# Query up-projection weights in 128 and 64 rows, in one fused attention kernel

## The chip, the cores and the metric

The kernel runs on one core of one Trainium2 chip. The metric is device time in microseconds (us), from the start of the program to its end; lower is better.

## What is computed

A two-layer perceiver on 128 tokens of width 512: each layer has a cross attention to 12544 context rows, a self attention (the first one with a state-space block behind it) and a feed-forward part. The change touches only the query side of the first cross attention:

```python
H, HD = (16, 128)
KVC, QC, R = (128, 192, 64)
kv_c = kv @ W_kvc
q_c = q @ W_dq                                     # 128 x 512 by 512 x 192
q_nope = (q_c @ W_uq).reshape(b, lq, H, HD)        # 192 x 2048
q_rope = (q_c @ W_qr).reshape(b, lq, H, R)         # 192 x 1024
k_nope = (kv_c @ W_uk).reshape(b, lk, H, HD)
...
scores = (einsum(q_nope, k_nope) + einsum(rope(q_rope), rope(k_rope))) * scale
good = (k_ids <= qs) & (k_ids >= qs - LOOKBACK)    # 9 context rows for each token
```

The latent has 192 features. TensorE sums over at most 128 rows, so every product with `W_uq` or `W_qr` is made of two.

## The kernel before, in words

All engines run programs written out by hand. Each has its own queue, in order, and they meet at semaphores: `pe_s`, `act_s` and `dve_s` count the steps of TensorE (PE), ScalarE (ACT) and VectorE (DVE), and `L[...]` are the semaphores of loads. A group such as `l0x_a` counts 16 for every transfer in it, and a wait for 32 means that both of its transfers have landed.

SyncE (SP) issues all loads of the first stage one behind the other, with no wait between them (lines 300 to 325): tokens, constants, segment numbers, then `dq` (`W_dq`), `uq` (`W_uq` as two blocks of 96 rows side by side, so 96 partitions of 16 KB), `qr` (`W_qr` in the same form, each head doubled to 128 columns for the rotation), `uk`, `kr`, `kvc`, `uv`, `wv`, three tiles of context, `wo` and `cols`. Meanwhile GpSimd (POOL) gathers nine context rows (L498) and nine rows of the rotation table (L502) for each token with indirect DMAs, as soon as DVE has made the indices (L1385).

TensorE goes through the first stage in this order. It turns the normalised tokens (`turn_x`, L550). It waits for `l0x_a`, that is for `dq` and `uq` (L603), and makes the latent in two halves of 96 rows (L608, `q_latent0`); DVE copies it to SBUF (L1387, `qc0`). Then come 16 heads of `q_nope0`, each of two products over 96 rows (L616), and after a wait for `qr` and `uk` (L618) 16 heads of `q_rope0` in the same way (L623). `q_abs0` multiplies by `uk` (L631, 128 rows). DVE (L1356, L1393, L1398) and ACT (L1094) empty the PSUM banks. Behind that TensorE waits for the gathered rows and turns them (L550, `g0` to `g8`), projects them (L654, `kvc`) and goes on with scores, softmax and output.

An fp32 product of TensorE shows in the trace as two passes (two LDWEIGHTS and two MATMUL records): 32 products of L616 are 64 passes.

Wherever TensorE would wait in the first layer, `fill(n)` puts n products of another piece of work, the value projection of the second layer's context (L594, split in three products of high and low parts). ACT makes the high part (`wv_h`, `fill_h`), POOL the low part (`wv_l` at L512, `fill_l` at L508).

The addresses of `dq`, `uq` and `qr` stand in `L0X_W` (L60). Later tensors of the stage (`kcT`, `kr`, `krm` and others in `L0X_T`) lie over the same space.

Of the kernel before, what the change touches and what calls it, by code (L numbers as in the profile page):

```python
# [31 lines left out]
P = 128  # L32
D = 512
KC = D // P
H = 16
# [21 lines left out]
NEG = 1.0e30  # L57

L0X_W = dict(dq=0, uq=768, qr=4864, uk=8960, kr=11008, kvc=11136, uv=11648, wo=13696)  # L60
L0X_T = dict(g=21888, gT=26496, g2=31104, qn=32256, qr=34304, qa=36352,
             kcT=768, kcb=8320, kr=1920, krT=3072, krm=4864, vm=6016, vneg=7168,
             kb=26496, s=32256, pT=21888, ocT=23936, ohT=28288)
# [69 lines left out]
def build(nc, A, out):  # L133
    with ExitStack() as st:
# [27 lines left out]
        xT = sb("xT", [P, KC, P])  # L162
        cst = sb("cst", [P, 721])
        ones = sb("ones", [P, P])
        cols = sb("cols", [P, 204])
# [7 lines left out]
        pk = st.enter_context(nc.psum_tensor("pk", [P, 8, 512], F32))  # L173
# [9 lines left out]
        def R(off, *shape, rows=P):  # L183
            n = 1
            for s in shape:
                n *= s
            v = big[0:rows, off:off + n]
            if len(shape) == 1:
                return v
            names = "abcd"[:len(shape)]  # L190
            return v.rearrange(f"p ({' '.join(names)}) -> p {' '.join(names)}",
                               **dict(zip(names, shape)))

        rows0 = R(L0A_W["rows"], 4 * D)
# [22 lines left out]
        gathered = sem("gathered")  # L217
        gathered2 = sem("gathered2")
        loads = {n: sem("ld_" + n) for n in (
            "x cst seg l0x_a l0x_b l0x_c l0x_d l0x_o cols rows0 wv l0a_a l0a_b l0a_c l0a_d l0a_o w1 w2 w3 l1x_wq l1x_wp l1x_k "  # L220
            "ctx0 ctx1 l1a_q l1a_k l1a_o router shared shared_d").split()}
        gate_up_in = [sem(f"ld_gate_up{s}") for s in range(SLOTS)]
        down_in = [sem(f"ld_down{s}") for s in range(SLOTS)]
# [74 lines left out]
        L = loads  # L298
# [4 lines left out]
        def _(sp):  # L303
            def load(dst, name, group):
                sp.dma_start(dst, A[name]).then_inc(L[group], 16)
# [3 lines left out]
            sp.dma_start(seg_i[:, 0:1], A["seg"].rearrange("a t -> t a")).then_inc(L["seg"], 16)  # L309
            sp.dma_start(seg_i[:, 1:1 + P], A["seg"].broadcast_to([P, P])).then_inc(L["seg"], 16)  # L310
            w = L0X_W
            load(R(w["dq"], 768), "dq", "l0x_a")
            load(R(w["uq"], 4096, rows=96), "uq", "l0x_a")
            load(R(w["qr"], 4096, rows=96), "qr", "l0x_b")
            load(R(w["uk"], 2048), "uk", "l0x_b")
            load(R(w["kr"], 128), "kr", "l0x_c")
            load(R(w["kvc"], 512), "kvc", "l0x_c")
# [15 lines left out]
            w = L0A_W  # L333
# [21 lines left out]
            w = L1X_W  # L355
# [58 lines left out]
            w = L1A_W  # L414
# [35 lines left out]
            w = MOE_W  # L450
# [95 lines left out]
        def _(pe):  # L546
            mm = nc.tensor.matmul
# [28 lines left out]
            def bank4(b, h, rows=P, n=P):  # L576
                return pk[0:rows, b + h // 4, (h % 4) * n:(h % 4 + 1) * n]
# [22 lines left out]
            w, t = L0X_W, L0X_T  # L600
            pe.wait_ge(L["cst"], 16)
            turn_x(0, 0)
            pe.wait_ge(L["l0x_a"], 32)  # L603
            pe.wait_ge(*dve_s["xT0"])
            wdq = R(w["dq"], KC, 192)
            for h in range(2):
                for c in range(KC):
                    m = mm(pk[0:96, 1, h * P:(h + 1) * P], wdq[:, c, h * 96:(h + 1) * 96], xT[:, c, :],  # L608
                           start=(c == 0), stop=(c == KC - 1))
            m.then_inc(*pe_s.done("q_latent0"))  # L610
            pe.wait_ge(*dve_s["qc0"])
            qc = R(w["dq"], 2, P, rows=96)
            wuq = R(w["uq"], 2, 2048, rows=96)
            for h in range(H):
                for c in range(2):
                    m = mm(bank4(2, h), wuq[:, c, h * P:(h + 1) * P], qc[:, c, :], start=(c == 0), stop=(c == 1))  # L616
            m.then_inc(*pe_s.done("q_nope0"))
            pe.wait_ge(L["l0x_b"], 32)  # L618
            wqr = R(w["qr"], 2, 2048, rows=96)
            for h in range(H):  # L620
                b = (6 + h // 4) % 8
                for c in range(2):
                    m = mm(pk[:, b, (h % 4) * P:(h % 4 + 1) * P], wqr[:, c, h * P:(h + 1) * P], qc[:, c, :],  # L623
                           start=(c == 0), stop=(c == 1))
            m.then_inc(*pe_s.done("q_rope0"))
            pe.wait_ge(*dve_s["qn0"])
            pe.wait_ge(*act_s["qn0"])
            wuk = R(w["uk"], H, P)
            qn = R(t["qn"], H, P)
            for h in range(H):  # L630
                m = mm(bank4(2, h), wuk[:, h, :], qn[:, h, :], start=True, stop=True)  # L631
# [5 lines left out]
            for j in range(WIN):  # L637
# [6 lines left out]
                for c in range(KC):  # L644
                    m = turn(pk[:, (6 + j) % 8, c * P:(c + 1) * P], g[:, j, c * P:(c + 1) * P])
# [6 lines left out]
            for j in range(3):  # L652
                for c in range(KC):
                    m = mm(pk[:, j, 0:384], wkvc[:, c, :], gT[:, 3 * j:3 * j + 3, c, :],  # L654
                           start=(c == 0), stop=(c == KC - 1))
# [5 lines left out]
            for j in range(WIN):  # L661
                m = mm(pk[:, 3 + j // 3, (j % 3) * P:(j % 3 + 1) * P], kcT[:, j, :], R(w["kr"], P), start=True, stop=True)
# [3 lines left out]
            kr = R(t["kr"], WIN, P)  # L666
            for j in range(WIN):
                m = turn(pk[:, j // 3, (j % 3) * P:(j % 3 + 1) * P], kr[:, j, :])
            m.then_inc(*pe_s.done("krT"))
            for b in range(NB):  # L670
                m = turn(bank4(3, b, rows=WK), R(t["kcb"], NB, WK)[:, b, :])
# [5 lines left out]
            qa, qr, krT = R(t["qa"], NB, P), R(t["qr"], NB, P), R(t["krT"], WIN, P)  # L677
            for b in range(NB):
                o = pk[:, b // 4, (b % 4) * WK:(b % 4 + 1) * WK]
                mm(o, qa[:, b, :], kcT[:, :, b * TB:(b + 1) * TB], start=True, stop=False)  # L680
                m = mm(o, qr[:, b, :], krT[:, :, b * TB:(b + 1) * TB], start=False, stop=True)
# [4 lines left out]
            for b in range(NB):  # L686
                m = turn(bank4(0, b, rows=WK), pr[:, b, :])
# [6 lines left out]
            for b in range(NB):  # L694
                if b == 12:
                    pe.wait_ge(fill_copied, 7)
                m = mm(bank4(4, b), kb[:, b, :], pT[:, b, :], start=True, stop=True)
# [5 lines left out]
            for h in range(H):  # L703
                m = mm(bank4(0, h), wuv[:, h, :], ocT[:, h, :], start=True, stop=True)
# [8 lines left out]
            w, t = L0A_W, L0A_T  # L713
# [20 lines left out]
            for h in range(8):  # L734
                r = 64 * (h % 2)
                m = mm(pk[:, h % 2, (h // 2) * P:(h // 2 + 1) * P], qk[r:r + 64, h // 2, :],
                       qk[r:r + 64, 4 + h // 2, :], start=True, stop=True)
# [4 lines left out]
            for h in range(8):  # L742
                m = turn(bank4(0, h), pr[:, h, :])
# [5 lines left out]
            for h in range(8):  # L749
                r = 64 * (h % 2)  # L750
                m = mm(pk[r:r + 64, 2, (h // 2) * P:(h // 2 + 1) * P], v[:, h * 64:(h + 1) * 64],
                       pT[:, (h % 2) * 4 + h // 2, :], start=True, stop=True)
# [22 lines left out]
            for c in range(DC):  # L775
                m = mm(pk[:, 4, 0:P], xp[:, c, 0:P], uc[:, c, :], start=(c == 0), stop=(c == DC - 1))
            m.then_inc(*pe_s.done("dt2"))
            for c in range(DC):
                m = mm(pk[0:32, 5, 0:P], xp[:, c, P:160], uc[:, c, :], start=(c == 0), stop=(c == DC - 1))
# [7 lines left out]
            for s in range(NS):  # L787
                m = mm(bank4(0, s), ident[0:32, s:s + 1].broadcast_to([32, P]), bcT, start=True, stop=True)
# [3 lines left out]
            for s in range(NS):  # L792
                m = mm(bank4(4, s), ident[0:32, NS + s:NS + s + 1].broadcast_to([32, P]), bcT, start=True, stop=True)
# [4 lines left out]
            for c in range(DC):  # L798
# [4 lines left out]
                for s in range(NS):  # L803
                    m = mm(pk[:, c // 4, (c % 4) * P:(c % 4 + 1) * P], ident, hc[:, s, :],  # L804
                           start=(s == 0), stop=(s == NS - 1))
# [532 lines left out]
        def _(dve):  # L1338
            V = nc.vector
# [8 lines left out]
            def step(ins, name):  # L1348

                ins.then_inc(*dve_s.done(name))  # L1350
                dve.wait_ge(*dve_s[name])
# [32 lines left out]
            link(V.tensor_scalar(sc[:, 9:10], sc[:, 8:9], -8.0, 0.0, ALU.add, ALU.max))  # L1384
            step(V.tensor_scalar(idx[:, :], jrow, sc[:, 9:10], None, ALU.add), "idx")  # L1385
            dve.wait_ge(*pe_s["q_latent0"])
            step(V.tensor_copy(R(w["dq"], 2 * P, rows=96), pk[0:96, 1, 0:2 * P]), "qc0")  # L1387
            two("q_nope0", t["qn"], 2, key="qn0")
            dve.wait_ge(*pe_s["q_rope0"])
            qr = R(t["qr"], NB, H, TB)  # L1390
# [437 lines left out]
def _chunks(a, p=P):  # L1828

    k, n = a.shape  # L1830
    return np.ascontiguousarray(a.reshape(k // p, p, n).transpose(1, 0, 2)).reshape(p, -1)

def _swapped(a):

    return np.concatenate([a, a[..., 32:], a[..., :32]], axis=-1)
# [89 lines left out]
```

## Time and profile before

| | us |
|---|---|
| median of 3 runs | 1421.61 |
| the 3 runs | 1415.89, 1421.61, 1423.73 |
| the profiled execution, its own time | 1417.26 |
| its span, first to last instruction | 1415.4 |
| PE busy | 1284.5 (91%) |
| DVE busy | 757.3 (54%) |
| ACT busy | 511.6 (36%) |
| POOL busy | 248.5 (18%) |

Times in the profile count from the start of the span, which is 1.9 us shorter than the execution's time. A MATMUL record's length includes the time that the data takes through the array, and the next one starts before it ends; the pace of TensorE is read from starts, or from a group's whole length over its count.
### The profile page before, as it was taken

The page shows a single profiled execution, that of the slowest core. Times are in us where ns is not written, and L with a number is a line of the kernel's source. Part 1 is how long each engine was busy: PE and PEld are TensorE (multiplying, and loading weights), DVE is VectorE, ACT ScalarE, POOL GpSimd, SP SyncE. Part 2 cuts the span into 40 slices and gives each one's busy share as a digit, 9 for nine tenths or more (in the row PEclk, how much of TensorE's full clock was granted, in tenths as well). Part 3 has the DMA queues.
Part 4 walks back from the last instruction along what each step waited for, and adds up shares of the span by engine and source line. Part 5 has one row for each costly group of instructions (what it writes and reads, how often), then busy time and mean ns, then how long its engine had stood idle before and what let it go on. Part 6 is the DMA issues. An engine that isn't in the chain of part 4 may idle for free.

```text
span 1415.4 us, 26980 instructions
## 1 busy us (share of the span) xinstructions
PE 1284.5 (91%) x12218; PEld 945.4 (67%) x12218; DVE 757.3 (54%) x571; ACT 511.6 (36%) x707; POOL 248.5 (18%) x114
## 2 busy tenths in 40 slices
PE   5999999999999999999999999889989996868765
PEld 5876798887766666667776775677778784855211
DVE  1533778996336665543333335378979994243100
ACT  0220554775223222222322221367768781012000
POOL 5320316554312332221211210000000000000000
PEclk9999989999999999999999999999999996879988
DMA  9577535333333333414223322686666552352895
GB/s 273 218 294 304 186 127 170 120 123 131 141 119 119 119 119 136 149 74 160 108 89 146 122 75 89 252 342 254 246 239 216 214 174 86 143 222 89 325 418 244
DMA packets 51650, 253.93 MB, mean 179 GB/s; under 512 B 6208, under 2 KB 7744, under 8 KB 29072
## 3 DMA queue, kind: packets, MB, share of 16 engines
q1 hardware_dynamic: 44480, 238.24, 45.5%
q10 hardware_dynamic: 6048, 11.01, 2.4%
q0 software_dynamic: 1008, 2.95, 0.6%
q8 instruction: 96, 1.57, 0.5%
q14 instruction: 18, 0.15, 0.0%
HBM read 200.54 MB, written 51.64 MB: 178 GB/s over the span
## 4 chain that ended last, share of the span: by engine, by line
PE 72%; DVE 13%; issue 8%; DMA 5%; SPq 1%; ACT 1%; POOL 0%; DVEq 0%; POOLq 0%; ACTq 0%
PE pk L847 18%; PE pk L594 9%; PE pk L857 9%; PE pk L868 7%; DVE big L1661 6%; PE pk L896 5%; PE pk L884 4%; PE pk L563 3%; PE pk L571 3%; DMA big<-in_moe 3%; PE pk L804 2%; DVE big L1640 2%; PE pk L879 2%; PE pk L1052 2%; PE pk L550 1%
## 5 line engine op out<-in xcount | busy, mean ns | idle before, releaser
L1640 DVE TENSOR_REDUCE big<-pk 128x4 f32<-128x2048 f32 (+1 forms) x100 | 224.9, 2249 | 265.8 <-PE pk L868 265.6
L1094 ACT ACTIVATE big<-pk 128x512 f32<-128x512 f32 (+5 forms) x136 | 81.2, 608 | 439.9 <-PE pk L857 143.3
L1661 DVE TENSOR_TENSOR big<-big 128x2048 f32<-128x2048 f32 x97 | 222.3, 2292 | 32.7 <-ACT big L1273 17.0
L1257 ACT ACTIVATE big<-pk,cols 128x512 f32<-128x512 f32 (+1 forms) x100 | 67.9, 679 | 249.9 <-PE pk L847 249.9
L508 POOL TENSOR_TENSOR fill_l<-big,fill_h 128x512 fp32r<-128x512 f32 x56 | 105.1, 1882 | 155.1 <-ACT fill_h L1094 155.1
L1273 ACT ACTIVATE big<-pk 128x1536 f32<-128x1536 f32 (+2 forms) x98 | 123.8, 1264 | 0.0
L868 PE MATMUL pk<-big 32*128 32x512 f32 (+1 forms) x800 | 112.9, 633 | 7.4 <-DVE big L1640 7.4
L896 PE MATMUL pk<-big 128*32 128x128 f32 x3136 | 110.8, 278 | 8.0 <-issue 6.4
L884 PEld LDWEIGHTS pk<-big 32*128 32x128 f32 x3136 | 107.5, 189 | 13.8 <-issue 10.1
L884 PE MATMUL pk<-big 32*128 32x128 f32 x3136 | 108.1, 272 | 9.1 <-issue 9.1
L896 PEld LDWEIGHTS pk<-big 128*32 128x32 f32 x3136 | 82.0, 110 | 22.7 <-issue 10.1
L538 POOL TENSOR_TENSOR ctx_l_a<-big,ctx_h_a 128x2048 fp32r<-128x2048 f32 (+1 forms) x13 | 57.4, 4414 | 217.8 <-ACT ctx_h_a L1247 217.8
L594 PE MATMUL pk<-wv_h,fill_h 128*128 128x512 f32 x224 | 91.1, 407 | 0.0
L594 PE MATMUL pk<-wv_h,fill_l 128*128 128x512 f32 x224 | 89.4, 399 | 0.0
L594 PE MATMUL pk<-wv_l,fill_h 128*128 128x512 f32 x224 | 88.9, 397 | 0.0
L491 POOL TENSOR_TENSOR rstd<-var,mhalf 128x1 f32<-128x1 f32 (+1 forms) x8 | 4.6, 570 | 477.5 <-DVE var L1680 329.5
L538 POOL TENSOR_TENSOR ctx_l_b<-big,ctx_h_b 128x2048 fp32r<-128x2048 f32 x12 | 55.0, 4580 | 170.5 <-ACT ctx_h_b L1247 170.5
L847 PE MATMUL pk<-ctx_h_a,wk_h 128*128 128x512 f32 (+1 forms) x208 | 82.6, 397 | 1.4 <-DVE big L1627 1.4
L1271 ACT ACTIVATE big<-pk 128x512 f32<-128x512 f32 x98 | 58.7, 599 | 63.9 <-PE pk L884 51.3
L847 PE MATMUL pk<-ctx_h_a,wk_l 128*128 128x512 f32 (+1 forms) x208 | 79.5, 382 | 0.0
L847 PE MATMUL pk<-ctx_l_a,wk_h 128*128 128x512 f32 (+1 forms) x208 | 79.2, 381 | 0.0
L847 PE MATMUL pk<-ctx_h_b,wk_h 128*128 128x512 f32 x192 | 78.3, 408 | 0.9 <-DVE big L1633 0.9
(309 smaller groups left out, 2120.1 us busy)
## 6 DMA issues: line engine op xcount, KB each, us to landing
big<-in_moe SPq DMA_DIRECT2D x32, 1024.0 KB, 15.9
big<-in_ctxT SPq DMA_DIRECT2D x24, 1024.0 KB, 6.9
k_spill<-big SPq DMA_DIRECT2D x24, 1024.0 KB, 4.6
big<-k_spill SPq DMA_DIRECT2D x24, 1024.0 KB, 5.0
big<-v_spill SPq DMA_DIRECT2D x24, 1024.0 KB, 5.3
big<-in_moe SPq DMA_DIRECT2D x32, 512.0 KB, 17.8
v_spill<-big SPq DMA_DIRECT2D x10, 1024.0 KB, 4.8
v_spill<-big SPq DMA_DIRECT2D x36, 256.0 KB, 3.4
```

The source lines that it names most:

```text
L508: nc.gpsimd.tensor_tensor(fill_l[i % 3][:, :, :], fill_raw[i % 3], fill_h[i % 3][:, :, :].bitcast(F32), ALU.subtract).then_inc(fill_split, 1)
L538: nc.gpsimd.tensor_tensor(ctx_l[b % 2][:, 0:nt], ctx_raw[b % 2][:, 0:nt], ctx_h[b % 2][:, 0:nt].bitcast(F32), ALU.subtract).then_inc(ctx_s ...
L594: m = mm(pk[:, fill_bank(i), :], x[i % 3][:, k // 3, :], a[:, k // 3, :], start=(k == 0), stop=(k == 3 * KC - 1), skip_group_check=True)
L847: m = mm(pk[:, 4 + i % 4, 0:n], a[:, c, gs], x[b % 2][:, 0:nt, c, :], start=(c == 0 and j == 0), stop=(c == KC - 1 and j == 2))
L857: m = mm(pk[:, 4 + i % 4, :], x[b % 2][:, kt, c, :], a[:, c, :], start=(c == 0 and j == 0), stop=(c == KC - 1 and j == 2))
L868: m = mm(pk[:, j, 0:n], qT[r, g, :], k_new[b % 2][r, g, 0:n], start=True, stop=True)
L884: m = mm(pk[:, (4 * T + j) % 7, g * P:(g + 1) * P], k_old[b % 2][r, g, kt * P:(kt + 1) * P], qT[r, g, :], start=False, stop=(g == 3), skip ...
L896: m = mm(pk[32 * j:32 * j + 32, 7, g * P:(g + 1) * P], v_old[b % 2][:, kt, 32 * h:32 * h + 32], p_T[T % 2][:, j, g * P:(g + 1) * P], start ...
L1094: return nc.scalar.activation(dst, src, ACT.Copy)
L1273: m = nc.scalar.activation(p_T[T % 2][:, 1:1 + n, :], pk[:, b1:b1 + n, :], ACT.Exp, scale=scale)
L1640: V.tensor_reduce(peak[:, b, 4 * g:4 * g + 4], pk[:, 0:4, 0:KEYS[b]], AX, ALU.max).then_inc(max_done, 1)
L1661: V.tensor_tensor(p_sum, p_sum, p_T[T % 2], ALU.add).then_inc(added, 1)
```

## The change

`dq` gets 64 doubled columns: its columns 128 to 191 stand twice, so each row has 4 times 256 numbers (512 KB in place of 384 KB). The first product of the latent then gives 128 rows (features 0 to 127), the second gives features 128 to 191 twice, on partitions 0 to 63 and again on 64 to 127. The first 128 rows of `W_uq` and `W_qr` are loaded as `uq` and `qr` (128 partitions of 8 KB, 1 MB each); their last 64 rows are stacked in one new tensor `qb`, those of `W_uq` on partitions 0 to 63 and those of `W_qr` on 64 to 127 (1 MB). In each projection all 16 products over 128 rows come first, then all 16 over 64 rows, which add to the same PSUM. The number of products and their columns stay as they were. The loads signal apart: `dq` alone (`l0x_q`), `uq` with `qb` (`l0x_a`), `qr` (`l0x_r`), `uk` (`l0x_b`).

```diff
-L0X_W = dict(dq=0, uq=768, qr=4864, uk=8960, kr=11008, ...)
+L0X_W = dict(dq=0, uq=1024, qb=3072, qr=5120, uk=8960, kr=11008, ...)
...
-            load(R(w["dq"], 768), "dq", "l0x_a")
-            load(R(w["uq"], 4096, rows=96), "uq", "l0x_a")
-            load(R(w["qr"], 4096, rows=96), "qr", "l0x_b")
+            load(R(w["dq"], 1024), "dq", "l0x_q")
+            load(R(w["uq"], 2048), "uq", "l0x_a")
+            load(R(w["qb"], 2048), "qb", "l0x_a")
+            load(R(w["qr"], 2048), "qr", "l0x_r")
             load(R(w["uk"], 2048), "uk", "l0x_b")
...
-            pe.wait_ge(L["l0x_a"], 32)
+            pe.wait_ge(L["l0x_q"], 16)
             pe.wait_ge(*dve_s["xT0"])
-            wdq = R(w["dq"], KC, 192)
+            wdq = R(w["dq"], KC, 2 * P)
             for h in range(2):
                 for c in range(KC):
-                    m = mm(pk[0:96, 1, h * P:(h + 1) * P], wdq[:, c, h * 96:(h + 1) * 96], xT[:, c, :],
+                    m = mm(pk[:, 1, h * P:(h + 1) * P], wdq[:, c, h * P:(h + 1) * P], xT[:, c, :],
                            start=(c == 0), stop=(c == KC - 1))
             m.then_inc(*pe_s.done("q_latent0"))
             pe.wait_ge(*dve_s["qc0"])
-            qc = R(w["dq"], 2, P, rows=96)
-            wuq = R(w["uq"], 2, 2048, rows=96)
+            pe.wait_ge(L["l0x_a"], 32)
+            qc = R(w["dq"], 2, P)
+            wuq, wqb = R(w["uq"], H, P), R(w["qb"], H, P)
+
+            def rope_bank(h):
+                return pk[:, (6 + h // 4) % 8, (h % 4) * P:(h % 4 + 1) * P]
+
             for h in range(H):
-                for c in range(2):
-                    m = mm(bank4(2, h), wuq[:, c, h * P:(h + 1) * P], qc[:, c, :], start=(c == 0), stop=(c == 1))
+                mm(bank4(2, h), wuq[:, h, :], qc[:, 0, :], start=(h % 4 == 0), stop=False, skip_group_check=True)
+            for h in range(H):
+                m = mm(bank4(2, h), wqb[0:64, h, :], qc[0:64, 1, :], start=False, stop=True, skip_group_check=True)
             m.then_inc(*pe_s.done("q_nope0"))
-            pe.wait_ge(L["l0x_b"], 32)
-            wqr = R(w["qr"], 2, 2048, rows=96)
+            pe.wait_ge(L["l0x_r"], 16)
+            wqr = R(w["qr"], H, P)
             for h in range(H):
-                b = (6 + h // 4) % 8
-                for c in range(2):
-                    m = mm(pk[:, b, (h % 4) * P:(h % 4 + 1) * P], wqr[:, c, h * P:(h + 1) * P], qc[:, c, :],
-                           start=(c == 0), stop=(c == 1))
+                mm(rope_bank(h), wqr[:, h, :], qc[:, 0, :], start=(h % 4 == 0), stop=False, skip_group_check=True)
+            for h in range(H):
+                m = mm(rope_bank(h), wqb[64:128, h, :], qc[64:128, 1, :], start=False, stop=True, skip_group_check=True)
             m.then_inc(*pe_s.done("q_rope0"))
+            pe.wait_ge(L["l0x_b"], 16)
             pe.wait_ge(*dve_s["qn0"])
             pe.wait_ge(*act_s["qn0"])
...
-            step(V.tensor_copy(R(w["dq"], 2 * P, rows=96), pk[0:96, 1, 0:2 * P]), "qc0")
+            step(V.tensor_copy(R(w["dq"], 2 * P), pk[:, 1, 0:2 * P]), "qc0")
...
-    a["dq"] = _chunks(I[p + "dq"])
-    a["uq"] = _chunks(I[p + "uq"], 96)
-    a["qr"] = _chunks(_swapped(I[p + "qr"].reshape(192, H, 64)).reshape(192, -1), 96)
+    dq, uq = I[p + "dq"], I[p + "uq"]
+    qr = _swapped(I[p + "qr"].reshape(192, H, 64)).reshape(192, -1)
+    a["dq"] = _chunks(cc([dq, dq[:, P:]], axis=1))
+    a["uq"], a["qr"] = uq[:P], qr[:P]
+    a["qb"] = cc([uq[P:], qr[P:]])
```

## Rows read from the trace of the kernel before

**Rows 1.** The page: the span, busy time by engine, the chain's shares.

```profile
span 1415.4 us, 26980 instructions
PE 1284.5 (91%) x12218; PEld 945.4 (67%) x12218; DVE 757.3 (54%) x571; ACT 511.6 (36%) x707; POOL 248.5 (18%) x114
...
PE 72%; DVE 13%; issue 8%; DMA 5%; SPq 1%; ACT 1%; POOL 0%; DVEq 0%; POOLq 0%; ACTq 0%
```

**Rows 2.** The chain of waits, first 110 us: start, length, what.

```profile
3.06 14.30 DMA big<-in_uq
17.41 3.74 PE pk L608 x16
21.24 0.43 DVE big L1387
21.71 9.78 PE pk L616 x64
31.49 7.15 PE pk L623 x64
38.64 3.59 PE pk L631 x32
...
47.33 7.98 PE pk L654 x24
```

**Rows 3.** DMA issues of the first 60 us: size, us from issue to landing.

```profile
big<-in_uq SPq DMA_DIRECT2D x1, 1536.0 KB, 14.3
big<-in_qr SPq DMA_DIRECT2D x1, 1536.0 KB, 21.4
big<-in_uk SPq DMA_DIRECT2D x1, 1024.0 KB, 24.6
...
big<-in_wv SPq DMA_DIRECT2D x1, 1024.0 KB, 31.7
...
big<-in_dq SPq DMA_DIRECT2D x1, 384.0 KB, 8.1
```

**Rows 4.** Timeline of the SP queue: when it issued three of them.

```profile
2.58 0.43 SPq L305 DMA_DIRECT2D big<-in_dq  x1
3.06 0.43 SPq L305 DMA_DIRECT2D big<-in_uq  x1
3.53 0.43 SPq L305 DMA_DIRECT2D big<-in_qr  x1
```

**Rows 5.** Stretches: length, busy time of PE to POOL, clock, DMA share, GB/s.

```profile
6.50:10.70 4.20, 0.67 (x4) 0.27 (x2) 1.23 (x4) 0.00 (x0) 0.95 (x1) 1.00 1.07 271
10.70:17.40 6.70, 0.00 (x0) 0.00 (x0) 0.00 (x0) 0.00 (x0) 4.94 (x6) 1.00 1.00 241
17.40:24.00 6.60, 6.01 (x26) 5.67 (x27) 0.42 (x1) 0.00 (x0) 5.01 (x6) 1.00 0.97 240
24.00:31.90 7.90, 7.90 (x61) 7.90 (x61) 0.30 (x1) 0.37 (x1) 6.07 (x7) 1.00 1.02 387
39.30:52.00 12.70, 11.51 (x78) 9.45 (x77) 11.34 (x21) 6.82 (x10) 8.28 (x4) 1.00 0.99 404
```

**Rows 6.** Stretches inside L616, with its passes in the PE count.

```profile
22.00:26.00 4.00, 4.00 (x20) 4.00 (x20) 0.00 (x0) 0.00 (x0) 2.98 (x4) 1.00 0.97 295
27.00:31.00 4.00, 4.00 (x39) 4.00 (x38) 0.00 (x0) 0.00 (x0) 2.97 (x4) 1.00 1.05 399
```

**Rows 7.** Timeline of PE where products over 128 rows give way to 32.

```profile
198.61 0.61 PE L563 MATMUL pk<-big 128*128 128x128 f32 x4
199.15 1.04 PE L788 MATMUL pk<-xn,cst 32*128 32x128 f32 x7
```

**Rows 8.** Groups of PE instructions by form: count, busy us, mean ns.

```profile
L788 PE MATMUL pk<-xn,cst 32*128 32x128 f32 x32 | 3.8, 273 | 0.0
L631 PE MATMUL pk<-big 128*128 128x128 f32 x32 | 3.7, 275 | 0.0
```

**Rows 9.** The gathers (L498): issue times and us from issue to landing.

```profile
L498 POOL DMA_INDIRECT big<-in_ctx,idx x9: 942/946/1156, 9.8 to 20.0; - x9
DMA to landing us min/median/max: 13.7/14.8/17.0
```

**Rows 10.** Timeline of all engines behind `q_abs0`.

```profile
39.29 1.91 ACT L1094 ACTIVATE wv_h<-big 128x2048 fp32r<-128x2048 f32 x1 [6.74 <-DMA big<-in_wv]
41.28 4.55 POOL L512 TENSOR_TENSOR wv_l<-big,wv_h 128x2048 fp32r<-128x2048 f32 x1 [9.15 <-ACT wv_h L1094]
42.05 4.09 PE L550 MATMUL pk<-cst,big 128*128 128x128 f32 x36
42.25 1.58 ACT L1094 ACTIVATE big<-pk 128x512 f32<-128x512 f32 x3 [1.05 <-PE pk L631]
```

**Rows 11.** Two stretches of a later stage, one at the low clock.

```profile
204.20:214.40 10.20, 10.20 (x36) 8.72 (x35) 7.93 (x4) 8.14 (x6) 0.00 (x0) 0.50 0.01 2
```

More of the change, by code:

```diff
@@ L57 @@
 NEG = 1.0e30
-L0X_W = dict(dq=0, uq=768, qr=4864, uk=8960, kr=11008, kvc=11136, uv=11648, wo=13696)
+L0X_W = dict(dq=0, uq=1024, qb=3072, qr=5120, uk=8960, kr=11008, kvc=11136, uv=11648, wo=13696)
 L0X_T = dict(g=21888, gT=26496, g2=31104, qn=32256, qr=34304, qa=36352,
@@ L219, in build @@
         loads = {n: sem("ld_" + n) for n in (
-            "x cst seg l0x_a l0x_b l0x_c l0x_d l0x_o cols rows0 wv l0a_a l0a_b l0a_c l0a_d l0a_o w1 w2 w3 l1x_wq l1x_wp l1x_k "
+            "x cst seg l0x_q l0x_a l0x_r l0x_b l0x_c l0x_d l0x_o cols rows0 wv l0a_a l0a_b l0a_c l0a_d l0a_o w1 w2 w3 l1x_wq l1x_wp l1x_k "
             "ctx0 ctx1 l1a_q l1a_k l1a_o router shared shared_d").split()}
```

## Prediction, made before the changed kernel was run

> **What bounds the kernel now.** I read the page first: PE is busy 91% of the span and has 72% of the chain that ended last [rows 1]. So time is won only where PE stands idle on the chain, or where its work shrinks. The chain of the first 110 us shows the one large idle piece in reach of this change [rows 2]: it runs through the transfer of `uq` from its issue at 3.06 for 14.30 us, to 17.4, and only then starts the latent (L608). From there PE, DVE and PE again follow without a gap until the gathered rows are projected at 47.33. Everything behind hangs on steps of that chain and not on a time of its own; so what q_nope (L616, start 21.71) is moved by, the end is moved by, unless some load or gather with a time of its own comes in between.
>
> The DMA issues and the SP queue give the landings [rows 3, 4]: `dq` 2.58 + 8.1 = 10.7, `uq` 3.06 + 14.3 = 17.4, `qr` 3.53 + 21.4 = 24.9, `uk` about 28.6, `wv` about 39.3. The latent needs only `dq`, which lay there 6.7 us before it was used. The stretches then show the second thing [rows 5]: the DMA engines are busy all the time (share about 1.0) but move 241 and 240 GB/s from 10.7 to 24.0, while the 96-partition transfers `uq` and `qr` are under way, and 387 and 404 GB/s afterwards, when all transfers have 128 partitions. From `dq`'s landing to `uq`'s, 1536 KB (1.57 MB) took 6.7 us.
>
> **The change part by part.**
>
> *The latent starts on `dq` alone.* `dq` grows by 128 KB (0.13 MB); at 271 GB/s, the rate of 6.5 to 10.7 [rows 5], that is 0.5 us, so it lands at about 11.1 (10.5 if less crowding by its neighbours helps it, 11.3 if not). The 16 passes took 3.74 us and the copy with its signals brought L616 4.3 us behind the start of L608 (21.71 - 17.41) [rows 2]. They moved 128 columns of tokens against 96 columns of weights and now 128; L631, with 128 by 128, has the same pace at full speed as the 96-row forms (3.59 us for 32 passes and 7.15 for 64, 0.112 us each) [rows 2], so I take nothing for it. q_nope could start at 11.2 + 4.3 = 15.5 as far as the latent goes. The DVE copy goes from 96 to 128 partitions of the same 256 columns: nothing.
>
> *The new wait for `uq` and `qb`.* Together they are 2 MB (2.10 MB) where `uq` was 1.57 MB. If 128 partitions bring the rate of the later stretches, 2.10 / 0.404 = 5.2 us behind `dq`: landing at 16.3. If they bring nothing, 2.10 / 0.241 = 8.7 us: landing at 19.8. I take the first, since the low rate begins and ends with the 96-partition transfers, and the rows of 387 and 404 have gathers or other queues beside them too; the other end stays for the range. Queued behind this wait on PE is all the rest of the stage; DVE and ACT (the two copies of q_nope) wait for that, nothing else does. So q_nope starts at 16.3 instead of 21.71: 5.4 us earlier. The latent's 15.5 lies just ahead of it and is cover, not cost.
>
> The Trainium skill (SBUF — State Buffer, Door 1: The DMA port swizzle) says that partitions 0 to 63 reach only half of SBUF's 16 DMA ports, the other half serving 64 to 127. By it 96 partitions load half of the ports with 64 rows and half with 32, so they take the time of 128 and run at three quarters of the full rate. The trace shows 241 against 404, which is 0.6: it agrees in direction and is worse in size. By the rule alone the new rate would be 241 x 4/3 = 321 GB/s, the landing 11.1 + 6.5 = 17.6, and the shift 4.1 us.
>
> *The products.* There are as many as before, 64 passes for each projection. Forms over 32 rows in one row group run as fast as those over 128: 3.8 us for 32 passes (L788) beside 3.7 (L631) [rows 8]. So 64 rows cost as much as 96, with no gain, since all of a group use the same rows of the array. What is new is four changes between 128 and 64 rows: inside q_nope, into q_rope, inside it, and into q_abs. The nearest row goes from 128 to 32 [rows 7]: the four passes of L563 in 0.61 us start 0.112 apart, so the last of them starts at 198.95 and L788 0.20 later; L788's first seven passes take 1.04 us where 6 x 0.112 + 0.27 = 0.94 would do. That is 0.09 + 0.10 = 0.19 us for a change. Four of them cost 0.8 us (bounds: 0, if they hide in the pipeline, to 1.4, if one at the low pace costs twice). The Trainium skill (TensorEngine Tiling (Array Packing), Key Properties) says that a change of tiling mode drains TensorE; that is why these are worth counting, and heads done one by one would have had some 60 of them.
>
> *TensorE's pace at the start.* PE made 20 passes in 22 to 26 and 39 in 27 to 31 [rows 6]: 0.2 against 0.103 us, which are the two levels, 1.2 and 2.4 GHz, though the column prints 1.00 for both. It rose some 5 us into the unbroken run of L616, and L616 took 9.78 us against 7.15 for L623 [rows 2], so the low level costs 2.6 us there. In the new kernel L616's run is again preceded by the latent and a short gap (about 1 us where it was 0.6), so I leave those 2.6 us as they are, with 0.9 us either way for where in the run the rise falls.
>
> *The loads behind.* `qr` no longer takes 1.57 MB at 240 but 1.05 MB at about 400, beside the gathers: it lands before 22, and q_rope wants it at about 26. The two weights and their new third go from 3.15 MB at 240 (13.1 us) to 3.15 MB at 404 (7.8 us), so all later landings come 5.3 - 0.5 = 4.8 us earlier. SP issues one transfer more (0.43 us [rows 4]), ahead of a queue that is 20 us behind: nothing. The waits with a time of their own are two. The nine gathers landed at 20.0 + 17.0 = 37.0 at the latest [rows 9], and PE wants them at 42.05 [rows 10], in future at 37.4: even if they gained nothing they would just be there. `wv` landed at 39.3; ACT makes `wv_h` of it in 1.91 us, and only then copies q_abs, at 42.25 [rows 10]. With `wv` at 34.5 this lies 2.8 us clear; with `wv` at its old time ACT would be free at 41.2, where it is wanted at 37.6, and about 3 us of the gain would wait there. POOL's `wv_l` ended at 45.83 [rows 10], 9 us before its first use; it is cover enough.
>
> *Sum.* 5.4 - 0.8 = 4.6 us. The profiled execution took 1417.3, so 1412.7 by its own measure. It lies 4.3 below the median of the three runs, and the mean of all four is 1419.6. I forecast the median of the new kernel as 1419.6 - 4.6 = **1415.0 us**. Its own range, with 3.0 to 6.5 us of gain and 3 us of scatter, is 1410 to 1419.5.
>
> **The rivals.**
>
> *A. The low DMA rate belongs to the start of the program, not to 96 partitions.* Against it: the stretch from 6.5 to 10.7 already moved 271, and 387 begins just when the last 96-partition transfer is through [rows 3, 5]. For it: nothing else in this trace has 96 partitions to compare. Then q_nope starts at 19.8 and the gain is 1.9 - 0.8 = 1.1 us: 1418.5.
>
> *B. A later wait takes over.* Gathers or `wv` don't move up with the weights, because the gathers now compete with faster transfers. PE or ACT then stops behind q_abs, and 2 to 3 us are given back: gain 2, 1417.5.
>
> *C. Slower: the low clock falls elsewhere.* 36 passes in 10.2 us at clock 0.50 [rows 11] is half speed for 5.1 us of loss; the page's mean of PE's clock is what such stretches leave. They follow idle gaps of PE, and a start moved by 5 us may let more of them fall on busy stretches. The 4.6 us are gone from one such stretch more; by that mechanism the kernel ends slower from about the second, 1419.6 - 4.6 + 10.2 = 1425. Nothing in the change alters the gaps downstream, so it needs chance; the 7.8 us between the three runs say that such chance exists and mostly cancels.
>
> *D. More than I take.* PE's pace rises already during the latent, now 1 us from q_nope: the 2.6 us of L616 go as well, with 5.4 - 0.8 + 2.6 = 7.2 us of gain: 1412.4.
>
> **How the numbers follow.** Forecast 0.60, A 0.13, B 0.12, C 0.06, D 0.09. The range of 8 in 10 spans D's and A's values with scatter of some 3 us: 1408.5 to 1421. A measurement of this kernel can tell about 0.5% (7.1 us) from no change. The forecast of 4.6 us is 0.32%, within it; scatter carries a third of its chance and all but a third of D's beyond 7.1 us: 0.60 x 0.28 + 0.09 x 0.6 + little of A and B = 0.24 for faster. C gives most of 0.04 for slower. The remaining 0.72 is within 0.5%.
>
> **What the changed profile would show.** Right: L608 starts near 11.2; L616 starts at about 16.3, released by a DMA (`uq` or `qb`); GB/s of the stretch from 11 to 17 near 400; 64 passes each in some 9.9 and 7.5 us with three gaps of 0.2 us in starts at the changes of rows; `g0` starts near 37.4, and L654 near 42.7 with no new releaser. Wrong: L616 starting behind 19 (A); PE's L550 released by a gather, or ACT's copy of q_abs right behind `wv_h` (B); a shift of 4 to 5 us at 100 us which is gone at the end, with a lower mean clock (C); more than 7 us already at L623 (D).

## The result and the profile after

| | before | changed |
|---|---|---|
| median, first comparison (7 runs each) | 1417.64 | 1407.85 |
| lowest to highest | 1413.35 to 1423.73 | 1403.92 to 1410.63 |
| span of the profiled execution | 1415.4 | 1408.8 |

The ratio is 0.9933, with a 95% interval from 0.9911 to 0.9955: faster by 6 to 13 us. Two more comparisons gave 0.9951 [0.9918, 0.9983] and 0.9939 [0.9918, 0.9961]. Over all 31 runs of the changed kernel and 100 of the kernel before the means are 1408.4 and 1416.5, 8.2 us apart with a standard error of 0.85. The medians and ratios of e9 and e10 below leave out one slow run of each, of 6560 and 4268 us.

The page of the changed kernel differs little as a whole [rows 1]:

```profile
span 1408.8 us, 26982 instructions
PE 1282.7 (91%) x12218; PEld 943.7 (67%) x12218; DVE 757.5 (54%) x571; ACT 511.8 (36%) x707; POOL 256.7 (18%) x114
```

The chain of waits shows what moved (start, length, what). It answers to [rows 2]:

```profile
3.53 11.90 DMA big<-in_qb
15.57 5.44 PE pk L621 x32
21.00 3.77 PE pk L623 x32
24.77 3.77 PE pk L628 x32
28.54 3.77 PE pk L630 x32
32.30 3.78 PE pk L638 x32
...
41.19 7.98 PE pk L661 x24
```

The first projection now starts at 15.57 in place of 21.71, released by the load of `qb`, and the projection of the gathered rows (L654 before, L661 now) at 41.19 in place of 47.33: 6.1 us both times. From `q_nope` to the end of `q_abs` TensorE takes as long as before (15.57 to 36.08, before 21.71 to 42.23). The reason why the start could move is in the DMA issues (size, us from issue to landing) and in the stretches, beside [rows 3] and [rows 5]:

```profile
big<-in_uq SPq DMA_DIRECT2D x1, 1024.0 KB, 9.2
big<-in_qb SPq DMA_DIRECT2D x1, 1024.0 KB, 11.9
big<-in_qr SPq DMA_DIRECT2D x1, 1024.0 KB, 15.1
...
big<-in_wv SPq DMA_DIRECT2D x1, 1024.0 KB, 24.8
...
big<-in_dq SPq DMA_DIRECT2D x1, 512.0 KB, 7.5
...
big<-in_ctx,idx POOLq DMA_INDIRECT x9, 7.9
```

```profile
6.50:10.70 4.20, 1.38 (x6) 0.98 (x6) 1.23 (x4) 0.00 (x0) 0.86 (x1) 1.00 1.00 375
10.70:17.40 6.70, 4.78 (x29) 4.62 (x28) 0.42 (x1) 0.00 (x0) 5.03 (x6) 0.94 1.01 423
17.40:24.00 6.60, 6.60 (x48) 6.48 (x48) 0.00 (x0) 0.00 (x0) 4.92 (x6) 0.80 1.01 391
```

423 GB/s where it was 241, and 391 where it was 240, with the DMA engines as busy as before. All landings come sooner: `wv` at about 33.4 in place of 39.3, the gathers 7.9 us after their issue in place of 14.8. The clock column reads 0.94 and 0.80: in this execution the clock had risen during the latent and fell once more, from 16.7 to 20.1, behind the 1.9 us for which PE waited for `qb`. e12, the same program, shows the same; in e1, also the same, the pace stayed at the low level through the latent and rose at about 18.8. The first 32 passes of `q_nope` took 5.4 us in all three. The two profiled executions, before and after, end 6.6 us apart (spans of 1415.4 and 1408.8).

### The profile page after: what moved, and what is told of

It is laid out like the page before. It is cut to its first block, busy times and chain, and to the rows that moved or that the text cites. A ratio compares the mean times of both kernels' runs of the same rounds, so it can differ in the third digit from the quotient of the medians.

```text
span 1408.8 us, 26982 instructions
## 1 busy us (share of the span) xinstructions
PE 1282.7 (91%) x12218; PEld 943.7 (67%) x12218; DVE 757.5 (54%) x571; ACT 511.8 (36%) x707; POOL 256.7 (18%) x114
## 4 chain that ended last, share of the span: by engine, by line
PE 72%; DVE 12%; issue 8%; DMA 5%; SPq 1%; ACT 1%; POOL 0%; DVEq 0%; POOLq 0%; ACTq 0%
PE pk L854 18%; PE pk L595 9%; PE pk L864 9%; PE pk L875 7%; DVE big L1668 6%; PE pk L903 5%; PE pk L891 5%; PE pk L564 3%; PE pk L572 3%; DMA big<-in_moe 3%; PE pk L811 2%; DVE big L1647 2%; PE pk L886 2%; PE pk L1059 2%; PE pk L551 1%
## 5 line engine op out<-in xcount | busy, mean ns | idle before, releaser
L509 POOL TENSOR_TENSOR fill_l<-big,fill_h 128x512 fp32r<-128x512 f32 x56 | 113.3, 2027 | 148.5 <-ACT fill_h L1101 148.4
```

What stands on the lines that cost most here:

```text
L509: nc.gpsimd.tensor_tensor(fill_l[i % 3][:, :, :], fill_raw[i % 3], fill_h[i % 3][:, :, :].bitcast(F32), ALU.subtract).then_inc(fill_split, 1)
```

## The experiments

Theory S: the whole effect is the earlier start of the stage behind `q_abs`, and the whole of it takes both faster loads and earlier signals. Its rivals were a gain somewhere downstream (X), a DMA rate that has nothing to do with 96 partitions (A), and a gain from the order of products or the layout alone (L). "Projection start" below is the start of the products with `kvc`, L654 of the kernel before, each read from one profiled execution.

| kernel | projection start | runs | median | median less start |
|---|---|---|---|---|
| before (range of 4 sessions) | 47.33 | 7 to 35 each | 1416.0 to 1417.6 | 1369.2 (mean of all) |
| changed | 41.19 | 7 | 1407.85 | 1366.7 |
| e1, the same | 40.88 | 12 | 1407.94 | 1367.1 |
| e12, the same | 41.18 | 12 | 1407.88 | 1366.7 |
| e2, `dq` signal | 47.63 | 12 | 1416.88 | 1369.3 |
| e3, late start | 47.13 | 12 | 1417.75 | 1370.6 |
| e4, head by head | 71.42 | 6 | 1440.53 | 1369.1 |
| e5, `uq` signal | 40.73 | 12 | 1409.33 | 1368.6 |
| e6, segments later | 40.10 | 12 | 1410.31 | 1370.2 |
| e8, all signals | 44.51 | 12 | 1414.07 | 1369.6 |
| e9, paired | 38.65 | 11 | 1407.81 | 1369.2 |
| e11, by bank | 58.90 | 10 | 1424.42 | 1365.5 |

(e10 has its delay behind that point and is told below.) Over 33 us of spread in the start, the last column stays within 1365.5 to 1370.6; with means in place of medians it goes from 1366.9 to 1370.7, and e11 stands at 1368.0. So theory S holds: what the first stage gains or loses arrives at the end, to within some 2.5 us.

**e1 and e12: the changed kernel again.** No edit.

> The changed kernel once more, as it is. Theory S (start): the whole effect is the earlier start of the stage behind q_abs, 6.1 us in the trace (L654 at 47.33 before, L661 at 41.19 after), and the rest of the measured 9.8 us is scatter of the late stages. Expects a median 5 to 7 us below the kernel before. Theory X (extra): something behind the first stage gains 3 to 4 us of its own. Expects 9 to 10 us below again.

> The changed kernel once more, beside e9 and e10 and to settle the size of its gain: theory S 6.1 to 6.5 us (ratio 0.9955), theory X 9 to 10 us (0.9935). Nineteen runs against 36 of the kernel before have given 8.1 us with a standard error of 1.3.

Measured: 0.9951 and 0.9939, medians 1407.94 and 1407.88. The two theories stay 3 us apart and the pooled 8.2 +- 0.85 us lies between them. How far executions of one program differ shows in e1's profile. It led the kernel before by 6.4 us at the projection, by 9.8 at the last scan of DVE and by 11.5 at the end; the first profile of the changed kernel led by 6.1, 5.7 and 6.6. The last scan in the kernel before, the changed one and e1:

```profile
320.09 5.23 DVE L1572 TENSOR_TENSOR_SCAN big<-big 128x2048 f32<-128x2048 f32 x1
314.36 5.24 DVE L1579 TENSOR_TENSOR_SCAN big<-big 128x2048 f32<-128x2048 f32 x1
310.29 5.22 DVE L1579 TENSOR_TENSOR_SCAN big<-big 128x2048 f32<-128x2048 f32 x1
```

One stretch of the last two, the changed kernel first, e1 second (length, busy times, clock, DMA share, GB/s):

```profile
80.00:260.00 180.00, 170.28 (x906) 139.01 (x905) 116.13 (x111) 79.02 (x131) 50.01 (x32) 0.93 0.59 212
```

```profile
80.00:260.00 180.00, 170.49 (x949) 139.39 (x948) 120.84 (x113) 84.06 (x148) 56.42 (x34) 0.97 0.59 215
```

One program, busy for as long, and 43 passes more at a mean clock of 0.97 against 0.93. That is the scatter between runs, and one profile can't separate 2 us from it.

**e2: only the early signal, with the loads of before.**

```diff
-            load(R(w["dq"], 768), "dq", "l0x_a")
+            load(R(w["dq"], 768), "dq", "l0x_q")
...
-            pe.wait_ge(L["l0x_a"], 32)
+            pe.wait_ge(L["l0x_q"], 16)
...
             pe.wait_ge(*dve_s["qc0"])
+            pe.wait_ge(L["l0x_a"], 16)
```

> The kernel before with one edit: the latent waits for dq alone, q_nope for uq; layout, loads and products as before. Theory S with the low DMA rate due to 96 partitions: the stretch 10.7 to 17.4 stays near 240 GB/s, q_nope starts at uq's landing, 17.4 in place of 21.7, no gap at changes of rows; L654 and the end 4.3 us earlier (3.4 to 5.2 with where the clock rises). Rival A (the rate belongs to the program's start): the same rate here, so it tells nothing on A alone, but the new kernel's 423 GB/s does. Theory X, if the extra gain hangs on the layout: no more than 4.3.

Measured: 1.0003 [0.9981, 1.0024], no change. q_nope did start 4.6 us earlier. The timeline of PE shows where that went:

```profile
17.12 9.01 PE L617 MATMUL pk<-big 96*128 96x128 f32 x64 [2.96 <-DMA big<-in_uq]
28.80 10.14 PE L624 MATMUL pk<-big 96*128 96x128 f32 x64 [2.67 <-DMA big<-in_uk]
```

q_rope waited 2.67 us for `uk`, which it doesn't read: L618 waits for `qr` and `uk` together, and `uk` lands at 28.8. Behind that gap its 64 passes took 10.14 us and not 7.15, at the low level of the clock (0.52 from 27.5 to 34.5):

```profile
27.50:34.50 7.00, 5.70 (x26) 5.70 (x27) 0.00 (x0) 0.00 (x0) 3.77 (x4) 0.52 1.04 402
```

The projection starts at 47.63. This early signal alone brings nothing that the trace or the runs can show.

**e8: all four signals, still the loads of before.** As e2, and:

```diff
-            load(R(w["qr"], 4096, rows=96), "qr", "l0x_b")
+            load(R(w["qr"], 4096, rows=96), "qr", "l0x_r")
...
-            pe.wait_ge(L["l0x_b"], 32)
+            pe.wait_ge(L["l0x_r"], 16)
...
             m.then_inc(*pe_s.done("q_rope0"))
+            pe.wait_ge(L["l0x_b"], 16)
```

> The kernel before (96-row layout and loads) with four signals: latent waits for dq, q_nope for uq, q_rope for qr, q_abs for uk. In e2 q_rope still waited for qr and uk together, and uk landed at 28.8. If the earlier start alone is worth something once that wait is gone, q_nope starts at 17.1 as in e2, q_rope follows at about 26 (qr lands at 24.9), q_abs at 33.5: L654 4 us earlier than before, and the end 4 us earlier. The difference to the changed kernel's 6.1 is what the faster loads of 128 rows bring less four changes of rows. If the layout is what matters (theory L): no more than 1 us.

Measured: 0.9997 [0.9968, 1.0026], median 1414.07. The projection starts 2.8 us earlier and not 4; the runs can't tell that from no change. The chain of waits goes through another load, and the timeline of PE prices it:

```profile
7.62 31.50 DMA big<-in_wv
39.14 1.92 ACT wv_h L1096
```

```profile
17.90 10.60 PE L617 MATMUL pk<-big 96*128 96x128 f32 x64 [3.43 <-DMA big<-in_uq]
39.05 2.78 PE L550 MATMUL pk<-cst,big 128*128 128x128 f32 x24
42.08 1.53 PE L550 MATMUL pk<-cst,big 128*128 128x128 f32 x12 [0.24 <-ACT big L1096]
```

This is rival B of the prediction, in a kernel where the loads stay slow: ACT makes `wv_h` when `wv` lands, and its copies of `q_abs` stand behind that. But it costs only 0.2 us: PE's turns of the gathered rows (L550) start 3.0 us earlier than before (39.05 for 42.05), the projection 2.8. What is missing to the expected 4 us went earlier. `uq` landed so that q_nope started at 17.90 and not at 17.1, and q_nope took 10.60 us where it took 9.78, with PE's clock at 0.50 from 18 to 24. So the separate signals alone are worth 2.8 us in the trace, of the changed kernel's 6.1.

**e7: is it the 96 partitions or the rows of 16 KB?**

```diff
-            load(R(w["uq"], 4096, rows=96), "uq", "l0x_a")
+            for o in (0, 2048):
+                sp.dma_start(R(w["uq"] + o, 2048, rows=96), A["uq"][:, o:o + 2048]).then_inc(L["l0x_a"], 16)
...
-            pe.wait_ge(L["l0x_a"], 32)
+            pe.wait_ge(L["l0x_a"], 48)
```

> The kernel before, uq loaded as two transfers of 96 partitions by 8 KB in place of one of 16 KB. If the low rate comes from the 96 partitions: the stretch 10.7 to 17.4 stays near 240 GB/s and uq lands near 17.4. If it comes from rows of 16 KB: near 400 GB/s, and uq lands near 15.

Measured (one execution, 1417.16 us):

```profile
10.70:17.40 6.70, 0.00 (x0) 0.00 (x0) 0.00 (x0) 0.00 (x0) 4.91 (x6) 1.00 1.03 236
17.40:24.00 6.60, 5.83 (x26) 5.49 (x27) 0.42 (x1) 0.00 (x0) 5.05 (x6) 1.00 0.99 227
```

236 GB/s with rows of 8 KB on 96 partitions, 423 with rows of 8 KB on 128. It is the partitions and not the rows of 16 KB. Rival A was out before this run: at the same time of the program, 10.7 to 17.4, the changed kernel moved 423 GB/s.

**e3: the new layout and loads without the early start.**

```diff
             pe.wait_ge(L["l0x_q"], 16)
+            pe.wait_ge(L["l0x_a"], 32)
+            pe.wait_ge(L["l0x_r"], 16)
```

> The changed kernel, but the latent waits for uq, qb and qr too: the new layout without the early start. The latent starts at about 18.6 (qr's landing in the changed kernel is 4.0 + 15.1 = 19.1 at most), q_nope at 23, L661 near 49.5: 2 us behind the kernel before. Theory S: 1 to 3 us slower than before. Theory X with the extra gain in the layout or in the loads that end earlier: 1 to 3 us faster than before.

Measured: 1.001 [0.9988, 1.0032]. The latent started at 18.98, q_nope at 23.11, as expected; but the projection at 47.13, not 49.5. The chain has the reason:

```profile
18.98 3.56 PE pk L611 x16
22.63 0.43 DVE big L1396
23.11 3.84 PE pk L623 x32
```

L623 (q_nope over 128 rows) took 3.84 us in place of 5.44: the clock had already risen when it began. Start and pace offset each other. With its loads early and its start late the kernel is no faster than before, which speaks against a gain from layout, order of products or idle DMA engines downstream.

**e4 and e11: how dear a change between 128 and 64 rows is.** e4 puts the two products of a head one behind the other, e11 those of four heads:

```diff
             for h in range(H):
                 mm(bank4(2, h), wuq[:, h, :], qc[:, 0, :], ...)
-            for h in range(H):
                 m = mm(bank4(2, h), wqb[0:64, h, :], qc[0:64, 1, :], ...)
```

```diff
-            for h in range(H):
-                mm(bank4(2, h), wuq[:, h, :], qc[:, 0, :], ...)
-            for h in range(H):
-                m = mm(bank4(2, h), wqb[0:64, h, :], qc[0:64, 1, :], ...)
+            for k in range(0, H, 4):
+                for h in range(k, k + 4):
+                    mm(bank4(2, h), wuq[:, h, :], qc[:, 0, :], ...)
+                for h in range(k, k + 4):
+                    m = mm(bank4(2, h), wqb[0:64, h, :], qc[0:64, 1, :], ...)
```

(and the same in q_rope)

> The changed kernel with both products of a head done one behind the other: 64 changes between 128 and 64 rows in place of 4. If a change costs 0.19 us, as the first pass groups of the changed kernel say (3.77 us for 32 passes in place of 3.58), the 60 more cost 11 us: L661 near 52.6, and the kernel ends 11 us above the changed one, some 2 to 5 above the kernel before. If changes hide in the pipeline when both operands are ready: within 1 us of the changed kernel.

> The changed kernel with four heads over 128 rows, then the same four over 64, in both projections: 16 changes of rows in place of 4. In e4, with 64 changes, the clock stayed at 0.50 from 17.6 to 65 and the stretch took 46 us where the changed kernel takes 16.7. Here eight passes stand between changes. If a change at the high clock costs 0.19 us as read from the changed kernel and the clock rises: 12 x 0.19 = 2.3 us later. If the clock stays low as in e4: some 15 us later.

Measured: e4 1.0164 [1.0134, 1.0193], 32 us above the changed kernel; e11 1.0078 [1.0049, 1.0107], 17 us above it. Both are far dearer than the count of changes. Stretches of e4 inside its two projections, its chain where the clock falls, and the chain of e11:

```profile
18.00:30.00 12.00, 12.00 (x35) 8.42 (x34) 0.00 (x0) 0.00 (x0) 8.95 (x11) 0.50 1.02 396
30.00:42.00 12.00, 12.00 (x35) 8.19 (x34) 1.23 (x1) 2.82 (x2) 3.89 (x3) 0.50 1.06 424
42.00:54.00 12.00, 12.00 (x34) 8.35 (x34) 0.00 (x0) 0.00 (x0) 2.31 (x1) 0.50 0.12 47
```

```profile
17.00 0.42 PE pk L621 x2
17.42 0.64 PE pk L622 x2
18.06 0.72 PE pk L621 x2
```

```profile
15.40 2.04 PE pk L622 x8
17.45 2.00 PE pk L624 x8
```

PE counts as busy all the time, 12.00 of 12.00, and in e4 the granted clock stays at 0.50 from 17.6 to 65. In e11 no change of the clock is recorded there, but the pace is the low one. e4's two passes and a change take 0.72 us, e11's eight and a change 2.00; so at the low level a pass is (2.00 - 0.72) / 6 = 0.213 us and a change 0.29. At the high level a change is 3.77 - 3.59 = 0.18 us in the changed kernel and 0.42 - 2 x 0.112 = 0.20 in e4 before its clock falls.

With 0.18 us for each change more, e4's 60 would cost 10.8 us and e11's 12 would cost 2.2. The two projections took 44.6 us in e4 (15.30 to 59.94) and 32.0 in e11 (15.40 to 47.42), where the changed kernel takes 16.7. The other 17 and 13 us are the low level, and `q_abs` behind them adds 2.5 us in both. So the changes themselves are a third of e4's loss and an eighth of e11's; the clock that stayed low while they went on is the rest. That the changes keep it low is argued from these two kernels; no run says by what they do it.

**e5 and e6: starting still earlier.** e5 gives `qb` a signal of its own, waited for ahead of q_nope's products over 64 rows; e6 also issues the two loads of the segment numbers behind `uq`.

```diff
-            load(R(w["qb"], 2048), "qb", "l0x_a")
+            load(R(w["qb"], 2048), "qb", "l0x_s")
...
-            pe.wait_ge(L["l0x_a"], 32)
+            pe.wait_ge(L["l0x_a"], 16)
...
+            pe.wait_ge(L["l0x_s"], 16)
             for h in range(H):
                 m = mm(bank4(2, h), wqb[0:64, h, :], ...)
```

> The changed kernel with one more signal: the 128-row products of q_nope wait for uq alone, the 64-row ones for qb. uq landed at 12.3 in the changed kernel and the latent was ready at 14.2, so q_nope starts at 14.2 in place of 15.57, and qb (15.4) lies there when it is wanted at 19 to 20. Theory S (start): L661 about 1.3 us earlier than in the changed kernel, near 39.8. The gap behind the latent shrinks from 1.9 to 0.6 us, so if the fall of the clock at 16.7 in the profiled run came from that gap, it is not seen here, and up to 1.7 us more come back.

> As e5_uq_signal, and the two loads of the segment numbers are issued behind uq in place of ahead of dq. DMA moved only 62 GB/s around 4.5 to 6 us, when these were under way. dq lands 1 to 1.5 us earlier, at about 9; q_nope starts near 13; L661 near 38.5; the gathers start 2 to 4 us later and land near 31, ahead of their use at 33.5. Theory S: 2.5 us faster than the changed kernel. Rival: the gathers or DVE's queue (its cast of the segment numbers stands ahead of the copy of the latent) become the wait, and nothing is gained over e5.

Measured: e5 0.9945 [0.9919, 0.9972], e6 0.9962 [0.9938, 0.9985]; neither is better than the changed kernel. e5's q_nope started at 14.26, as expected, but its first 32 passes took 6.29 us and not 5.44, more of them at the low level, so only 0.5 us was left at the projection (40.73). Its gap behind the latent was only 0.6 us, and the low level lasted until between 19 and 20 all the same, so the shorter gap gave none of the hoped 1.7 us back. In e6 q_nope started at 13.99 and not at 13, behind DVE's copy of the latent, and then its chain has the other rival of the expectation:

```profile
3.06 9.73 DMA seg_i<-in_seg
13.78 1.16 POOL big L499
...
23.99 11.02 DMA big<-in_ctx,idx
35.05 4.17 PE pk L551 x36
40.10 7.98 PE pk L662 x24
```

The indices came 4 us later, POOL issues nine gathers 1.25 us apart, and PE waited for the last of them until 35.05.

**e9 and e10: pairing the two row groups.** As e5, with both projections' products over 128 rows first, then:

```diff
+            for h in range(H):
+                n = mm(bank4(2, h), wqb[0:64, h, :], qc[0:64, 1, :], ...)
+                m = mm(rope_bank(h), wqb[64:128, h, :], qc[64:128, 1, :], ...)
```

e10 also moves ACT's `copy(wv_h, ...)` behind its copies of the turned rows.

> As e5_uq_signal, with the products over 64 rows of both projections in one run, a head of q_nope (partitions 0 to 63) and a head of q_rope (64 to 127) in turn. In the kernel before L736 does this with two row groups and its passes start in pairs 7 ns apart. If that holds here, 64 passes take the time of 32: 3.6 us less, and two changes of rows less (0.4 us); the copies of q_nope (1.2 us) now stand between the projections and q_abs, so 2.7 us remain. Theory S: L66x 2.7 us earlier than e5's 40.73 and the end as much. Rival W: wv lands at 33.4 and ACT makes wv_h until 35.4, ahead of its copy of q_abs, which is now wanted at about 34: 1 to 1.5 us of the 2.7 are given back there.

> As e9_paired, with ACT's copy wv_h moved behind its copies of the turned rows. Rival W right: 1 to 1.5 us earlier than e9 at the projection of the gathered rows. wv_l then ends about 44, where fill wants it at 45 to 46; if that is late, the time goes there and nothing is gained over e9.

Measured: e9 0.9932 [0.9907, 0.9957], e10 0.9955 [0.9928, 0.9981]; beside e12 of the same session (0.9939) no gain that can be told. The pairing itself works. The timeline of e9:

```profile
24.00 0.27 PE L629 MATMUL pk<-big 64*128 64x128 f32 x1
24.11 0.27 PE L628 MATMUL pk<-big 64*128 64x128 f32 x1
24.11 0.27 PE L629 MATMUL pk<-big 64*128 64x128 f32 x1
```

A pass of q_nope and one of q_rope start together every 0.11 us, and the projection starts at 38.65, 2.5 us ahead of the changed kernel, with rival W's wait for `wv` in the chain (0.7 us). The means of e9 and e12 differ by 0.5 us with a standard error of 1.5, so the runs neither show nor exclude those 2.5 us. In e10 the copy for `wv` is out of the way, the projection starts at 38.05, and then DVE becomes the bound, which no expectation had:

```profile
38.05 7.98 PE L661 MATMUL pk<-big 128*128 128x384 f32 x24 [1.19 <-DVE big L1411]
38.50 9.47 DVE L1419 SCALAR_TENSOR_TENSOR big<-xn,cst 128x128 f32<-128x128 f32 x9
38.93 4.64 POOL L513 TENSOR_TENSOR wv_l<-big,wv_h 128x2048 fp32r<-128x2048 f32 x1 [6.71 <-ACT wv_h L1101]
43.53 3.89 POOL L509 TENSOR_TENSOR fill_l<-big,fill_h 128x512 fp32r<-128x512 f32 x3
```

The same nine instructions took 2.87 us in the changed kernel. The shortest, median and longest of the nine, in ns, in e10 and in the changed kernel:

```profile
L1419 DVE SCALAR_TENSOR_TENSOR big<-xn,cst x9: 277/293/4606, 38.5 to 47.7; 128x128 f32<-128x128 f32 x9
L1419 DVE SCALAR_TENSOR_TENSOR big<-xn,cst x9: 276/277/1256, 43.4 to 46.0; 128x128 f32<-128x128 f32 x9
```

In e10 one of them lasted as long as POOL's `wv_l` beside it (4.64 us). In the changed kernel `wv_l` was long done, and only the last 1.1 us of `fill_l` lay beside the nine.

## Why the prediction was wrong

The median of 1407.85 lies 0.65 us below the range, the gain was 8 to 10 us where 4.6 was forecast, and faster by over 0.5% had a chance of only 0.24. The mechanism came as forecast: the first stage starts earlier and the shift arrives at the end. Terms of the sum were off. Of the 7.2 us between 1415.0 and 1407.85 the level of the kernel before makes 3.1, the step that failed most; the stage's gain, forecast as 4.6 and measured as 6.1, makes 1.5; 2 to 2.5 us are open.

*The level of the kernel before.* The step "the mean of all four is 1419.6" put the start of the sum 3.1 us too high: 100 runs have a mean of 1416.5. Three runs between 1415.9 and 1423.7 don't carry a level to 3 us; the profiled execution's own 1417.3 was the better one. With it the forecast would have been 1412.7.

*The start of q_nope: mechanism right, size off by 0.7 us.* `dq` landed at 2.58 + 7.5 = 10.1 and not 11.1; it had been slowed by the 96-partition transfer next to it, and 375 GB/s in its stretch in place of 271 shows that. From there `qb` took 5.3 us, forecast 5.2. The value from the rows was right to take, and the 321 GB/s that the prediction worked out from the rule was too low: measured 423. For the Trainium skill's port map (SBUF — State Buffer, Door 1: The DMA port swizzle) the traces agree that 96 partitions are slower, and find 0.57 of the full rate where three quarters would follow.

*TensorE's pace: the term I left at 2.6 us.* L621 took 5.44 us where 32 passes at the high level take 3.59, so the low level cost 1.85 us. That is 0.8 us less, and it pays for the four changes of rows, which were forecast at 0.8 and measured at 4 x 0.18 = 0.7. Hence 6.1 us at the projection in place of 4.6: 0.7 more from the start of q_nope, 0.8 from the pace.

*Gathers: right, with room. `wv`: right, with little.* The gathers landed by 31 (at most 10.6 us behind the last issue at 20.1), far ahead of 35.9. For `wv` the prediction's "2.8 us clear" is a slip: 34.5 and 1.91 make 36.4, which is 1.2 us ahead of 37.6. Measured it was 0.7 (`wv_h` done at 35.4, ACT's copies from 36.1). In e12 `wv` landed 1.5 us later and ACT's copies began at 36.8; the projection started at 41.18 all the same.

*The rest, 2 us, is open.* 8.2 +- 0.85 was measured where the stage gives 6.1 to 6.4. The changed kernel lies some 2 us below most of the column of the table in all three sessions, its neighbours e5, e6 and e9 don't, nor does e3 with the same layout. By means the three values are 1366.9, 1368.0 and 1366.9, e5's is 1368.0 and the other kernels' 1368.0 to 1370.7, with standard errors of 0.8 to 1.7, so part of the 2 us can be scatter. A favourable place of the low stretches of the clock would also do this, and e1's 3.4 us more of lead between the projection and the last scan show the size; that it does so on average was not shown.

*The chances.* A stage gain of 6.1 us, an open 2 and a bound of 7.1 put the outcome on the border. Rival A fell by the changed kernel's own 423 GB/s. B came true only where the loads stayed slow (e8), for 0.2 us. C didn't come; its premise, that the low stretches follow idle gaps of PE, doesn't fit the one it named: in the kernel before PE was busy without a gap from 180 to 214 us, and the clock fell at 204 [rows 11]. D came in part: the clock had risen during the latent in two of three profiles of this kernel and fell again behind the wait for `qb`. The stretch of the kernel before ahead of that of [rows 11]:

```profile
180.00:204.00 24.00, 24.00 (x168) 21.62 (x167) 17.68 (x38) 12.24 (x12) 5.22 (x4) 1.00 0.56 186
```

*What the prediction missed.* It gave no price to the parts of the change alone. The signal for `dq` alone is worth nothing (e2): `uk`'s landing at 28.6 stood 2.9 us ahead of the start of q_rope and became the bound. All four signals with the loads of before bring 2.8 us in the trace (e8), the faster loads without the early start 0.2 (e3, with q_nope 1.4 us later than before), and both together 6.1.

## What to carry to other kernels

Load weights over all 128 partitions, even if that means stacking unlike pieces and doubling some columns: the rate of the whole queue rises, and with it everything loaded later. Price an earlier start against every later wait on that engine, one by one, with its own landing; a signal shared by two loads is such a wait. Keep products of one row count together, and judge a reordering by the clock that it leaves, not by the price of the changes alone (e4, e11).

## What the runs showed of the hardware

- Stretches with transfers to 96 partitions ran at 227 to 241 GB/s with the DMA engines busy all the time, those with 128 alone at 387 to 423. On 96 partitions rows of 8 KB and of 16 KB gave the same (236 and 241). The transfer beside them was slowed too: `dq` took 7.8 to 8.1 us for 384 KB in the kernel before, e2, e7 and e8, and 7.2 to 7.5 for 512 KB in the changed kernel, e1, e3 and e12.
- TensorE can count as busy without a gap and stay at the low level: 34 to 35 passes in each 12 us of e4, busy 12.00, granted clock 0.50 for some 47 us, while products over 128 and 64 rows alternated.
- Products over partitions 0 to 63 and over 64 to 127, issued in turn, ran side by side at the full pace for both (e9): a pair every 0.11 us.
- Nine SCALAR_TENSOR_TENSOR of DVE took 9.47 us beside POOL's subtractions in e10, one of them 4.61 us beside a `wv_l` of 4.64, and 2.87 us in the changed kernel, where POOL worked beside the first 1.1 us. The Trainium skill (SBUF — State Buffer, Who interferes with whom) says that a DVE instruction with two SBUF inputs and a GpSimd one that reads SBUF take turns on a shared port; the trace of e10 agrees.
